# A gated cross-attention block of two layers: the preparation rebuilt, and the layer-0 reciprocals moved among the last batches

### Which function is being tuned?

```python
# x (32, 56, 128), ctx (32, 1500, 96), all fp32
x = x + tanh(g_xattn[0]) * L0_xattn(layernorm(x), ctx, ...)   # 1 head, E = 128
x = x + tanh(g_ffn[0])   * L0_ffn(layernorm(x), k0, k1, k2, s0, s1, s2)   # +-1 weights
x = x + tanh(g_xattn[1]) * L1_xattn(layernorm(x), ctx, ...)   # 16 heads of 64
x = x + tanh(g_ffn[1])   * L1_ffn(layernorm(x), ...)          # 16 experts, 4 chosen, and a shared one

def L0_xattn(m1, m2, ln1_g, ln1_b, ln2_g, ln2_b, Wq, bq, Wk, bk, Wv, bv, Wo, bo):
    x1, x2 = layernorm(m1, ln1_g, ln1_b), layernorm(m2, ln2_g, ln2_b)   # m1 is already normed
    q, k, v = x1 @ Wq + bq, x2 @ Wk + bk, x2 @ Wv + bv
    attn = softmax(q @ k.T * E ** -0.5)
    return (attn @ v) @ Wo + bo
def L1_xattn(x, context, Wq, Wk, Wv, Wo, bo):     # per head h
    attn = softmax((x @ Wq_h) @ (context @ Wk_h).T / 8)
    return concat_h(attn @ (context @ Wv_h)) @ Wo + bo
```

### Which lines change?

- x: the two norms in a row become one, from statistics per token (`bn_stats` on the untransposed x, variance folded for both norms), a scaling per token, and a transpose. Centring and the gain go into `wq0` through a product with `cenx`, the bias into `bqA`.
- Loads: context batches 0 and 1 are issued ahead of Wq and the batches 2 to 7 ahead of the other small weights; every stage-A load is cut into 112 and 13 partitions. The layer-1 Wo and the +-1 weights have a semaphore of their own.
- Weight fold: copies out of PSUM go to ScalarE, the split of `Mh` to GpSimd (`Mh_lo` after stage A), and the product `Nh`, its copies and the conversions of the +-1 weights stand after stage A.
- `idf` is made first on GpSimd, and the first transposes wait for it alone.
- Order on VectorE: statistics of batches 0 to 3 stand among the preparation, those of 4 and 5 behind the first maxima.
- Denominators: reciprocals directly on row C of `U0`, one partition, in pieces at the ends of batches 26, 27, 28, 30 and 31 and one after; the broadcast is an fp32 product with ones. The DMA round trip is gone.

```diff
+    INVERT_A = {26: (0, 8), 27: (8, 16), 28: (16, 24), 30: (24, 28), 31: (28, 30)}
 # SyncE
+            def load_a(b, k):
+                wait(eng, s["natA_lo"], b - RING + 1)
+                for ps_ in (slice(0, 112), slice(112, KP)):
+                    eng.dma_start(raw[k][ps_, :], ctx_v[b][ps_, :]).then_inc(s_rawA[k], 16)
+            for b in range(2):
+                load_a(b, b)
+            for dst, src in loadsq:
+                eng.dma_start(dst, src).then_inc(s["wq_in"], 16)
+            for b in range(2, RING):
+                load_a(b, b)
...
-            sums_out(U0, SPAN_B, s["sumB"])
-            parts_back(U0, SPAN_B, s["recB"], s["invB"])
 # GpSimd
-            layer_norms(0)
-            layer_norms(1)
+            eng.wait_ge(s["xs_v"], 1)
+            eng.tensor_tensor(smx[:, 2, :], smx[:, 2, :], nhalf[:, :].to_broadcast([128, 14]), ALU.pow)\
+               .then_inc(s["xs_rs"], 1)
...
+            eng.wait_ge(s["mh_ev"], 4)
+            eng.tensor_tensor(Mh_hi[:, :, :], Mf, ones[:, 0:1].unsqueeze(2).to_broadcast([128, H, C]), ALU.mult)\
+               .then_inc(s["mh_hi"], 1)
             rstd_a(1, 1)
+            low_a(0, 0)
             rstd_a(3, 3)
-            low_a(0, 0)
             low_a(1, 1)
 # ScalarE: the copies of xT, wqT, wkT, Mf, xn, then query and A0
+            for n in range(4):
+                turn_evac(n)
+            eng.wait_ge(s["xs_rs"], 1)
+            eng.activation(rstdx_ps, smx[:, 2, :], ACT.Copy).then_inc(s["xs_rc"], 1)
+            for t in range(4):
+                h0 = 8 * (t % 2) + t // 2
+                eng.wait_ge(s["mh_pe"], t + 1)
+                eng.activation(Mf[:, h0:h0 + 7:2, :], ps[:, MH_BANK[t], :].rearrange("p (t c) -> p t c", t=4)[:, :, 0:C],
+                               ACT.Copy, scale=WHOLE * float(DH) ** -0.5).then_inc(s["mh_ev"], 1)
 # VectorE
+            for t in range(14):
+                eng.bn_stats(stx[:, t, :], xnat[:, t, :]).then_inc(s["xs_st"], 1)
...
+            stats(0, 0, range(J))
+            eng.wait_ge(s["xs_rc"], 1)
+            for lo, hi in ((0, 4), (4, 8), (8, 14)):
+                eng.tensor_tensor(xnn[:, 128 * lo:128 * hi].rearrange("p (t d) -> p t d", d=128), xnat[:, lo:hi, :],
+                                  rstdx_ps[:, lo:hi].unsqueeze(2).to_broadcast([128, hi - lo, 128]), ALU.mult)\
+                   .then_inc(s["xs_x"], 1)
...
+            stats(1, 1, range(J))
+            variances(1, 1)
+            stats(2, 2, range(J))
...
+            normalise(0, 0)
...
+            stats(3, 3, range(J))
+            variances(3, 3)
+            normalise(1, 1)
             for c in range(3):
                 maximum_a(0, c)
             negated_a(0)
             row_a(0)
+            normalise(2, 2)
+            stats(4, 4, range(J))
+            stats(5, 5, range(J))
+            variances(5, 5)
             stage_a_items(eng, body_a)
 # in body_a, at its end
+                if isinstance(b, int) and b in INVERT_A:
+                    inverted_a(*INVERT_A[b])
+            def inverted_a(lo, hi):
+                eng.wait_ge(s["uA"], hi)
+                eng.reciprocal(U0[C:C1, lo * S:hi * S], U0[C:C1, lo * S:hi * S]).then_inc(s["invertB"], 1)
...
-            invert(SPAN_B, s["sumB"], s["recB"])
+            inverted_a(NB - 2, NB)
 # TensorE, after stage A
+            head_products(wvT, wo1, 128, C, s["nh_pe"], (0, 1, 0, 1), bank_of_nh)
             for q in range(4):
                 fill_c(0, q, 0)
             eng.wait_ge(s["fevC"], 4)
-            eng.wait_ge(s["invB"], 16 * NPART)
             for g in range(G):
-                eng.matmul(ps[0:C, g, 0:GT], spread[:, :], truncated(U0[:, cols_of(g)]), start=True, stop=True)\
+                eng.wait_ge(s["invertB"], g + 1 if g + 1 < G else len(INVERT_A) + 1)
+                eng.matmul(ps[0:C, g, 0:GT], ones[C:C1, 0:C], U0[C:C1, cols_of(g)], start=True, stop=True)\
                    .then_inc(s["bcB"], 1)
```

More of the change, by code:

```diff
@@ L58, in flamingo_two_layer_kernel @@
     STORE_AT = 2
+    INVERT_A = {26: (0, 8), 27: (8, 16), 28: (16, 24), 30: (24, 28), 31: (28, 30)}
+    TURN_BANK = (0, 1, 2, 6, 6, 4)
+    MH_BANK = (7, 6, 2, 1)
+    A0_BANK = (0, 1, 3, 5)
     NU = NE // 2 + 1
@@ L191, in flamingo_two_layer_kernel @@
         cen = part(C, rows=C)
+        cenx = part(128)
+        stx = part(14 * 6).rearrange("p (t n) -> p t n", n=6)
+        smx = part(14 * 3).rearrange("p (n t) -> p n t", n=3)
         raw += [part(J * C, rows=KP) for _ in range(RING - 2)]
@@ L210, in flamingo_two_layer_kernel @@
         bvA = sb("bvA", [E0, 1])
+        bqA = sb("bqA", [E0, 1])
         wo0 = sb("wo0", [E0, D])
@@ L327, in _ @@
                 eng.dma_start(dst, src).then_inc(s["w_in"] if n else s["x_in"], 16)
+            def load_a(b, k):
[8 more added lines that the diff above has]
+                load_a(b, b)
             for dst, src in loads3:
                 eng.dma_start(dst, src).then_inc(s["w2_in"], 16)
[L332 to L336, removed]
+            for dst, src in loads4:
+                eng.dma_start(dst, src).then_inc(s["w3_in"], 16)
             with eng.Fori(1, NB // RING) as i:
@@ L384, in _ @@
         def _(eng):
+            eng.memset(idf[:, :], 0.0).then_inc(s["ident"], 1)
+            eng.wait_ge(s["ident"], 1)
+            eng.affine_select(out=idf[:, :], in_=idf[:, :], compare_op=ALU.not_equal, fill=1.0,
+                              base=0, pattern=[[-1, 128]], channel_multiplier=1).then_inc(s["ident"], 1)
             n = 0
@@ L388, in _ @@
                 n += 1
-            for t in (idf, idb, idh):
+            for t in (idb, idh):
                 eng.memset(t[:, :], 0.0).then_inc(s["const"], 1)
@@ L475, in _ @@
             split_c(1, 1)
-            layer_norms(2)
-            layer_norms(3)
-            eng.wait_ge(s["ln_xn"], 4 * G)
+            eng.wait_ge(s["mh_hi"], 1)
+            eng.tensor_tensor(Mh_lo[:, :, :], Mf, Mh_hi[:, :, :], ALU.subtract).then_inc(s["mh_lo"], 1)
+            layer_norms(0)
+            layer_norms(1)
+            eng.wait_ge(s["ln_xn"], 2 * G)
             for g in range(G):
@@ L523, in _ @@
                 eng.dma_start(dst, src).then_inc(s["w1_in"], 16)
+            for dst, src in loadsk:
+                eng.dma_start(dst, src).then_inc(s["k_in"], 16)
             eng.wait_ge(s["row_in"], 16 * len(loads1))
@@ L530, in layer_norms @@
                     eng.activation(sqv[:, cols_of(g)], xc[:, cols_of(g)], ACT.Square).then_inc(s["ln_sq"], 1)
[L532 to L541, removed]
-            def fill_evac(src_bank, q, k, sig):
-                T = T_hi if q < 2 else T_lo
-                src = bank16(src_bank, fp16)[0:C1, 0:6 * 128].rearrange("p (j k) -> p j k", j=6)
-                eng.activation(T[k][0:C1, 6 * (q % 2):6 * (q % 2) + 6, 0:KP], src[:, :, 0:KP], ACT.Copy)\
-                   .then_inc(sig, 1)
-            def fill_a(b, r, quarters):
-                for q in quarters:
-                    eng.wait_ge(s["fillA"], 4 * b + q + 1)
-                    fill_evac((4, 7)[q % 2], q, r % 2, s["fevA"])
+            for t in range(4):
+                n = min(4, 14 - 4 * t)
+                eng.wait_ge(s["xt_pe"], t + 1)
+                eng.activation(xT[:, 512 * t:512 * t + 128 * n], ps[:, 6 + t % 2, 0:128 * n], ACT.Copy)\
+                   .then_inc(s["xt_ev"], 1)
             def scales_a(b, r):
@@ L568, in high_a, with turn_evac, fill_evac, fill_a @@
                                scale=SPLIT / WHOLE).then_inc(s["natA_hi"], 1)
+            def turn_evac(n):
+                half, (dst, width) = n % 2, ((wqT, 128), (wkT, C), (wvT, C))[n // 2]
+                eng.wait_ge(s["turn_pe"], n + 1)
+                v = ps[:, TURN_BANK[n], :].rearrange("p (t c) -> p t c", t=4)
+                eng.activation(dst[:, 4 * half:4 * half + 4, :], v[:, :, 0:width], ACT.Copy).then_inc(s["turn_ev"], 1)
+            for n in range(4):
+                turn_evac(n)
+            eng.wait_ge(s["xs_rs"], 1)
+            eng.activation(rstdx_ps, smx[:, 2, :], ACT.Copy).then_inc(s["xs_rc"], 1)
+            for t in range(4):
+                h0 = 8 * (t % 2) + t // 2
+                eng.wait_ge(s["mh_pe"], t + 1)
+                eng.activation(Mf[:, h0:h0 + 7:2, :], ps[:, MH_BANK[t], :].rearrange("p (t c) -> p t c", t=4)[:, :, 0:C],
+                               ACT.Copy, scale=WHOLE * float(DH) ** -0.5).then_inc(s["mh_ev"], 1)
+            for t in range(4):
+                n = min(4, 14 - 4 * t)
+                eng.wait_ge(s["xn_pe"], t + 1)
+                eng.activation(xn[:, 512 * t:512 * t + 128 * n], ps[:, t, 0:128 * n], ACT.Copy).then_inc(s["x1"], 1)
+            eng.wait_ge(s["prep_misc"], 11)
+            for g in range(G):
+                eng.wait_ge(s["q0"], g + 1)
+                eng.activation(qP[:, cols_of(g)], ps[:, g, 0:GT], ACT.Identity, bias=bqA[:, :]).then_inc(s["qT"], 1)
+            for g in range(G):
+                eng.wait_ge(s["a0"], g + 1)
```

(163 more changed lines are left out.)

118 lines of the change are left out of this document (60 added, 58 removed).

### What did one profiled run look like?

One profiled execution on the slowest core, in us unless ns is written; L12 is line 12 of the kernel. 1 busy time (PEld: TensorE's weight loads), 2 busy tenths in 40 slices (PEclk: granted clock), 3 DMA queues, 4 the chain that ended last, 5 costly groups with the idle time before them and its releaser, 6 DMA issues.

```text
span 1562.8 us, 31607 instructions
## 1 busy us (share of the span) xinstructions
PE 1401.6 (90%) x8596; PEld 807.3 (52%) x8596; DVE 1312.9 (84%) x2729; ACT 1097.0 (70%) x2223; POOL 390.3 (25%) x301
## 2 busy tenths in 40 slices
PE   6848787769989999999999999999999999897987
PEld 5636666645645545555555545555554544454333
DVE  4589999845698999999999999999999999566884
ACT  0257777754568989999998989999998999201332
POOL 2265656531331121121212111121212111001332
PEclk9767877878988999999999999999999999997999
DMA  7112222000000000000000000000000100100000
GB/s 189 64 51 82 79 75 74 1 31 1 1 30 3 30 15 29 15 29 15 22 22 15 29 15 29 15 29 16 18 27 15 32 0 0 10 0 1 6 7 12
DMA packets 24002, 44.18 MB, mean 28 GB/s; under 512 B 7884, under 2 KB 15628, under 8 KB 23948
## 3 DMA queue, kind: packets, MB, share of 16 engines
q1 hardware_dynamic: 21200, 41.20, 8.1%
q10 hardware_dynamic: 2748, 2.29, 0.6%
HBM read 42.09 MB, written 0.92 MB: 28 GB/s over the span
## 4 chain that ended last, share of the span: by engine, by line
PE 51%; DVE 27%; issue 12%; ACT 5%; DVEq 2%; DMA 1%; POOL 1%; ACTq 1%; SPq 0%; POOLq 0%
DVE mx L963 11%; PE ps L1420 5%; DVE work L982 5%; PE ps L1421 5%; PE ps L1425 4%; PE ps L1398 4%; PE ps L1426 4%; PE ps L1492 3%; DVE AU L810 2%; DVE mx L839 2%; PE ps L1218 2%; PE ps L1240 2%; ACT w L661 2%; PE ps L1450 2%; PE ps L1407 1%
## 5 line engine op out<-in xcount | busy, mean ns | idle before, releaser
L963 DVE TENSOR_REDUCE mx<-ps 128x1 f32<-128x500 f32 x672 | 451.7, 673 | 18.0 <-PE ps L1398 15.4
L661 ACT ACTIVATE w<-ps 125x448 f16<-125x448 f32 x704 | 402.4, 572 | 88.9 <-PE ps L1421 82.1
L982 DVE SCALAR_TENSOR_TENSOR work<-w,work 125x448 f16<-125x448 f16 x512 | 313.4, 617 | 4.3 <-ACT work L662 2.8
L662 ACT ACTIVATE work<-ps 125x448 f32<-125x448 f32 x512 | 299.6, 585 | 0.0
L1420 PE MATMUL ps<-AU,work 97*128 (+1 forms) x768 | 273.4, 356 | 18.9 <-DVE work L982 18.9
L1421 PE MATMUL ps<-AU,work 97*128 (+1 forms) x768 | 270.5, 352 | 0.0
L1425 PE MATMUL ps<-w,work 125*97 125x448 f16 x704 | 255.4, 363 | 5.6 <-DVE work L982 5.4
L1398 PE MATMUL ps<-work,AU 96*128 96x500 f16 x672 | 255.4, 381 | 3.9 <-DVE mx L963 2.4
L1426 PE MATMUL ps<-work 125*97 125x448 f16 x704 | 247.6, 352 | 0.0
L443 POOL TENSOR_TENSOR work<-work,part 125x576 f16<-125x576 f32 x64 | 72.1, 1148 | 697.5 <-PE ps L1426 690.0
L1425 PEld LDWEIGHTS ps<-w,work 125*97 125x97 f16 x704 | 87.4, 124 | 110.2 <-DVE work L982 57.8
(11 more groups left out here) (241 smaller groups left out, 2409.0 us busy)
## 6 DMA issues: line engine op xcount, KB each, us to landing
work<-in_ctx_dram SPq DMA_DIRECT2D x40, 562.5 KB
AU<-in_ctx_dram SPq DMA_DIRECT2D x24, 562.5 KB
AU<-in_x_dram SPq DMA_DIRECT2D x1, 896.0 KB, 5.5
out_dram<-work SPq DMA_DIRECT2D x4, 224.0 KB, 2.5
AU<-in_L_xattn_Wq_dram ACTq DMA_DIRECT2D x1, 512.0 KB, 6.0
AU<-in_L_xattn_Wo_dram ACTq DMA_DIRECT2D x1, 512.0 KB, 10.0
wg<-in_L_ffn_w_gate_dram SPq DMA_DIRECT2D x1, 512.0 KB, 8.9
wu<-in_L_ffn_w_up_dram SPq DMA_DIRECT2D x1, 512.0 KB, 10.7
```

Source lines behind the costliest of these rows:

```text
L661: eng.activation(P_hi[slot][:, :], ps[0:KP, u % 3, 0:HQ], ACT.Exp).then_inc(s["exhC"], 1)
L662: eng.activation(whole_c(u), ps[0:KP, u % 3, 0:HQ], ACT.Exp, bias=math.log(WHOLE)).then_inc(s["expC"], 1)
L963: eng.tensor_reduce(mx[:, t, c:c + 1], ps[0:QT, 5 + (n + k) % 2, 0:KC], AX.X, ALU.max)\
L982: eng.scalar_tensor_tensor(P_lo[slot][:, :], P_hi[slot][:, :], -SPLIT, whole_c(u), ALU.mult, ALU.add).then_inc(s["ploC"], 1)
```

### How long did it take before?

| | before |
|---|---|
| median of 3 runs | 1567.5 us |
| profiled execution, own time | 1564.5 us |
| span in the profile | 1562.8 us |
| granted TensorE clock, mean | 0.935 |
| PE busy | 1401.6 us (90%) |
| DVE busy | 1312.9 us (84%) |
| ACT busy | 1097.0 us (70%) |
| POOL busy | 390.3 us (25%) |

### What happened to the run time?

The kernel now needs 1.5% less time.

The changed kernel took 1542.62 us (median of four runs, 1536.68 to 1542.87), the kernel before beside it 1567.18 us; the ratio is 0.9849, with a 95% interval of 0.9818 to 0.9881. It is 24.6 us faster, where 37 were forecast, and lies inside the forecast's range. In a second comparison the ratio came out at 0.9853. Each trace is one execution: those of the changed kernel again (1534.8 us, median 1538.9) and of the kernel with the product in the preparation (1529.6, median 1534.1) are the shortest of their four.

A forecast was written before the change was run, and what follows sets the result against it. Only the path to the first score maximum and the turn after layer-0 attention change; gains there reach the end. 1567.5 - 36 (start) - 1 (turn, net of reciprocals) = 1530 us, range 1516 to 1546.

The forecast's parts named there:

- The norms: Preparation: two layer norms of x in a row, 37.0 to 65.9 us, give way to work estimated at 4 us.
- The statistics under the query: Preparation: context statistics of batches 0 to 2 run under query and A0, leaving about 10 us for normalisation, split and fill.
- the work pushed behind the first maxima: After the first maxima: statistics of batches 4 and 5 and a normalisation give back 6 us.
- The sum for the start: Path to the first score maximum: 53 us instead of 94.5, 42 earlier; net 36 us gained after 6 given back.
- the turn: Layer-0 attention to output projection: DMA wait goes, about 7 us of work replaces it, broadcast becomes fp32; 5 us gained.
- The reciprocals: Last layer-0 batches: 1,792 elements on one partition take 12 us of VectorE, mostly hidden; 4 us charged.

### Why was the prediction right in direction and 13 us short?

**The main cause of the measured gain is the rebuilt preparation.** It brought the first score maximum from 94.5 to 51.9 us and the copy of the first batch's sums from 105.5 to 69.2, 36.3 us earlier. With reciprocals as they had been and the weight product back in the preparation, so that little but the rebuilt preparation was left, the kernel took 0.9787 of the time before (1527.4 against 1560.3 us). The whole change is at 0.985: the new reciprocals and the product moved behind the layer-0 attention (stage A) cost time, and that is what is missing from the forecast.

**The norms.** The prediction said that the two norms in a row, 28.9 us, stood whole on the path. With both left out of the kernel before, the first maximum came 24.2 us earlier; conversions of the +-1 weights on VectorE took over the last 4. Right but for these 4 us, and the largest part.

**The statistics under the query.** The prediction let the statistics of the context batches 0 to 2 run under TensorE's work, and charged 6 us for the work pushed behind the first maxima. The 42.5 us won at the first maximum were 36.3 at the first sums, so 6.2 were given back. With the statistics put back behind the query, the first maximum came 9.6 us later and the first sums 4.7, and the kernel took 7.9 us more. Right. What is left of the 36.3 us, about 7 at the first sums if these two parts simply add, was not split by a run: it holds the half of the weight fold that left, the copies on ScalarE and the loads.

**The sum for the start came out right with a wrong term in it.** The prediction put 21.5 us ahead of the head products. They began at 26.5, because TensorE and VectorE waited until 20.6 us for the last small load, the query bias, issued behind the first two context batches (10.9 us to landing). Transposes, query and the folded query A0 then ran on TensorE without a gap until 43.2 us, and from there to the first maximum it took 8.8 us, where 13 had been put down for normalisation, split, fill and hand-overs. So the first maximum came at 51.9 us where 53 were forecast: two misses of 5 and 4 us that cancel, which is luck. The size is also less certain than it looks: a second execution of the same kernel had it at 46.2 us, with the head products at 3.4 us instead of 6.3.

**The step that failed is the turn**, forecast as 5 us gained: "the second product set, its four copies and the context fill stand in its place, about 7 us". The fill is the transposing of the first context batch of the layer-1 attention (stage C). Product, copies and fill took 13.5 us, 6.4 for the product and 7.2 for the fill, as the fill waits behind the product on TensorE and then goes back and forth with ScalarE through one PSUM bank. That is what the DMA trip had taken (13.8 us), in whose shadow the fill had been free. The broadcast in fp32 then took 6.3 us, not 1.7, where the sum had left 1.8 us for the difference (13.8 less 7 less the 5 gained). TensorE's granted clock was 0.50 there, as in the turn before; the eight fp32 products of 448 columns that come two steps later took 3.0 us at 1.00, so the low clock is about half of the broadcast (an estimate from these two rows). With the product alone moved back into the preparation, the broadcast began 8.4 us after the last sums, and from the last sums to stage C the kernel took 129.6 us against 136.8; with the old reciprocals alone put back it took 132.7, with both put back 129.7, before the change 130.0. Neither new part wins more than 0.4 us in the turn: the trip that was removed is paid for by the broadcast, and the product adds to it, 7.2 us beside the new reciprocals and 3.0 beside the old ones.

Of the 6.8 us that the turn lost (130.0 to 136.8), 4.1 had gathered at the first feed-forward product and 2.7 came behind it, in unchanged code. The 4.1 are 4.6 for the broadcast and 1.5 for the product behind it (5.5 us at a granted clock of 0.57, before 4.0 at 0.76), less 0.3 at the broadcast's start and 1.6 in the norm ahead of the feed-forward. The first 9.4 us of the feed-forward show where the 2.7 us begin, in the windows of the kernel before and of the changed one (the granted clock is the figure behind POOL's):

```profile
365.90:375.30 9.40, 9.26 (x40) 4.05 (x41) 4.29 (x7) 4.44 (x7) 0.00 (x0) 0.84 0.01 2
```

```profile
339.50:348.90 9.40, 9.40 (x35) 4.12 (x36) 3.75 (x6) 4.03 (x7) 0.00 (x0) 0.69 0.01 3
```

The granted clock is 0.69 instead of 0.84 there, and fewer products fit. All three executions with both new parts show 94.2 to 94.3 us from the first feed-forward product to stage C, the other five 91.5 to 91.6. That the clock is the whole of the 2.7 us is argued, not shown by a run of its own.

**The reciprocals were sized right, and their cost a little low.** Forecast: 12 us of VectorE, 4 of them on the path. The six took 12.1 us, and from the first to the last sums the batches lost 5.8 us (222.0 to 227.8). With the old reciprocals alone put back they took 223.1 us, so 4.7 of these go to the reciprocals; the last five intervals between batches took 28.6 us instead of 34.2, and the kernel 0.9797 of the time before (0.9760 to 0.9834, an interval that just meets the 0.9818 to 0.9881 of the whole change). In the tail VectorE had room, but not inside a batch. These rows show the reciprocal of batch 26 in the changed kernel with the maxima behind it, and below them the first maxima of this and the next two batches in the kernel with the old reciprocals, where the brackets give how long VectorE had waited for the scores:

```profile
263.31 2.95 DVE L912 RECIPROCAL AU<-AU 1x448 f32<-1x448 f32 x1
266.29 1.25 DVE L866 TENSOR_REDUCE mx<-ps 56x1 f32<-56x500 f32 x2
```

```profile
264.97 0.67 DVE L870 TENSOR_REDUCE mx<-ps 56x1 f32<-56x500 f32 x1 [1.95 <-PE ps L1331]
271.38 1.35 DVE L870 TENSOR_REDUCE mx<-ps 56x1 f32<-56x500 f32 x2 [0.83 <-PE ps L1331]
277.31 1.35 DVE L870 TENSOR_REDUCE mx<-ps 56x1 f32<-56x500 f32 x2 [1.34 <-PE ps L1331]
```

A piece of 2.95 us does not fit into a pause of 0.8 to 2.0 us: the scores are ready and the maxima come late. The chain of waits of the changed kernel runs for 7.5 us through the three reciprocals behind batches 26, 27 and 28.

**Sum.** Forecast -36 for the start and -1 for the turn with its reciprocals; traced -36.3, then +5.8 in the batches, +6.8 in the turn, and +1.7 us in the unchanged stages from stage C on, whose length varied by up to 7.4 us between kernels that are the same there. The measured 1542.6 us lie inside 1516 to 1546 only because the range was wide enough for a turn that lost 12.6 us instead of winning 1.

### What carries over to other kernels?

When a wait is taken away, list what ran in its shadow: a 13.8 us DMA trip that hid 7.2 us of fill was not worth 13.8 us, and moving a 6.4 us product into its place used up the rest. Work moved off the start is only won if it lands in a pause; here the pause was in the preparation, where the product cost about 1.8 us. Cut long work on a busy engine by the gaps between its dependants, not by the engine's total slack, and price a layout of one partition by the elements in its row.

### What did the runs show of the hardware?

- A reciprocal on VectorE costs by the elements of a row, whatever the number of partitions: 112 elements on one partition took 0.85 us, 448 took 2.95 us, so 6.3 ns for each further one. By the same line 168 elements would take 1.20 us, and that is what 168 on 128 partitions took. The Trainium skill ("VectorE: DVE Perf Modes", "First, the fixed hardware budget") says that the reciprocal runs as an iterated divide with a repeat count of 8, where an addition needs one slice; the trace agrees in this, that the 2.95 us of the reciprocal stand against 0.62 us for a two-operand fp32 pass over 448 elements.
- A short VectorE operation can last as long as a GpSimd one beside it. The cast of 14 elements took 3.02 us, from 300.58 us until GpSimd's 3.10 us operation, begun at 300.46, was over; right behind the end of GpSimd's work it took 0.18 in the kernel before. The Trainium skill ("SBUF — State Buffer", "SBUF: two separate sides") describes a port pair that the two share under an exclusive lock, held for a whole instruction, where the VectorE operation is in a two-port mode or has two SBUF inputs; the trace agrees as to the length, and which port mode the cast ran in it does not show.
- TensorE ran the same product at two speeds in two executions of one kernel, 6.33 and 3.37 us for 32 instructions at 26 us from the start, and with it the start moved by 5.6 us. The profile's figure for the granted clock reads 0.95 to 1.00 from 20 to 45 us in both, so in the first stretch of a trace the durations tell more than that figure.
